# Two stretches of 64-row TensorE work per loop step instead of four, with the order of all engines changed to match

**Trace summary.** The page is one execution under the profiler, slowest core; times in us unless marked ns, Lnnn a source line. Parts: engine busy times, 40 slices in busy tenths (PEclk is TensorE's granted clock), DMA queues, the critical chain, the costliest instruction groups (busy, mean ns, idle before and its releaser), DMA issues. The chain is left out here.

```text
span 3514.9 us, 176150 instructions
## 1 busy us (share of the span) xinstructions
PE 3236.4 (92%) x74420; PEld 2379.6 (68%) x74420; DVE 2651.8 (75%) x4448; ACT 2632.5 (75%) x4161; POOL 2958.4 (84%) x1763
## 2 busy tenths in 40 slices
PE   3670689999999999999999999999999999999994
PEld 1550467777777777777777777777777777777773
DVE  6565567777777777777777777777777777777776
ACT  3442368888888888888888888888888888888874
POOL 0321589999999999999999999999999999999991
PEclk8555799999999999999999999999999999999996
DMA  0004011111211111211111211111111112111111
GB/s 27 2 4 160 15 51 33 33 36 30 54 52 35 34 32 36 69 36 32 34 35 38 68 30 36 33 32 50 56 36 31 34 34 53 36 30 36 33 33 55
DMA packets 97446, 139.93 MB, mean 40 GB/s; under 512 B 31984, under 2 KB 41584, under 8 KB 96112
## 3 DMA queue, kind: packets, MB, share of 16 engines
q1 hardware_dynamic: 91680, 133.70, 15.0%
q10 hardware_dynamic: 5712, 5.49, 0.5%
HBM read 30.82 MB, written 4.19 MB: 10 GB/s over the span
## 5 line engine op out<-in xcount | busy, mean ns | idle before, releaser
L498 PE MATMUL R<-wqkv,xt 128*128 (+1 forms) x2304 | 1109.9, 605 | 13.5 <-POOL xt L806 6.6
L498 PEld LDWEIGHTS R<-wqkv,xt 128*128 128x128 f32 x2304 | 394.4, 191 | 309.8 <-issue 282.3
L811 POOL TENSOR_TENSOR rotated_q<-normed_q,scaled_tables 128x1024 f32<-128x1024 f32 x192 | 454.2, 2366 | 141.1 <-issue 120.2
L813 POOL TENSOR_TENSOR normed_q<-normed_q,scaled_tables 128x1024 f32<-128x1024 f32 x192 | 455.7, 2373 | 15.0
L822 POOL TENSOR_TENSOR rotated_k<-rotated_k,normed_k 128x1024 f32<-128x1024 f32 x192 | 452.7, 2358 | 15.1
L820 POOL TENSOR_TENSOR normed_k<-normed_k,scaled_tables 128x1024 f32<-128x1024 f32 x192 | 454.9, 2369 | 0.0
L818 POOL TENSOR_TENSOR rotated_q<-rotated_q,normed_q 128x1024 f32<-128x1024 f32 x192 | 454.6, 2367 | 0.0
L816 POOL TENSOR_TENSOR rotated_k<-normed_k,scaled_tables 128x1024 f32<-128x1024 f32 x192 | 453.4, 2361 | 0.0
L551 PEld LDWEIGHTS b<-attn_out_t,wo 128*128 128x128 f32 x3072 | 374.0, 192 | 90.9 <-issue 90.9
L551 PE MATMUL b<-attn_out_t,wo 128*128 128x128 f32 x3072 | 375.1, 275 | 0.3 <-issue 0.3
L698 ACT ACTIVATE attn_out_t<-R 128x1024 f32<-128x1024 f32 x192 | 196.9, 1026 | 207.2 <-PE R L510 207.2
(11 more groups left out here) (275 smaller groups left out, 6893.1 us busy)
## 6 DMA issues: line engine op xcount, KB each, us to landing
values_ring<-values_raw SPq DMA_DIRECT2D x1536, 64.0 KB, 2.0
wqkv<-in_Wqkv SPq DMA_DIRECT2D x6, 1536.0 KB, 6.7
wo<-in_Wo SPq DMA_DIRECT2D x6, 512.0 KB, 4.0
keys_t<-in_zeros SPq DMA_DIRECT2D x5, 512.0 KB, 3.9
w<-in_W ACTq DMA_DIRECT2D x1, 2304.0 KB, 13.3
Y<-in_hidden SPq DMA_DIRECT2D x1, 2048.0 KB, 7.3
memory_res<-in_hidden SPq DMA_DIRECT2D x8, 256.0 KB, 2.8
x_mid<-Y SPq DMA_DIRECT2D x8, 256.0 KB, 2.0
```

Source lines behind the costliest of these rows:

```text
L498: mm = pe.matmul(region[:, 512 * h:512 * h + 512], x_tile[:, par, :], wf[:, bass.ds(o, 512)], start=True, stop=True)
L811: pool.tensor_tensor(Q4(rotated_q[:, :]), swapped(normed_q[:, :]), table(1), ALU.mult).then_inc(s["q_sin"], 1)
L813: pool.tensor_tensor(Q4(normed_q[:, :]), Q4(normed_q[:, :]), table(0), ALU.mult).then_inc(s["q_cos"], 1)
```

**Old kernel.**

| what | value |
|---|---|
| time, median of 3 runs (range) | 3518.82 us (3514.95 to 3522.54) |
| the profiled execution: its own time, its span | 3516.77 us, 3514.9 us |
| PE, POOL, ACT, DVE busy over the span | 92%, 84%, 75%, 75% |
| start of the variance matmul in two successive steps | 2000.01 us, 2015.75 us |
| granted TensorE clock in the loop | 1.00 |

**Task.**

```python
# each layer, DIM = 128, HEADS = 16, DIM_HEAD = 64, WINDOW = 32, INNER = 1024
q, k, v = split(x @ Wqkv, 3)                      # 128 -> 3 * 1024
q, k = l2norm(q) * qs, l2norm(k) * ksc            # per head
q = q * cos * scale + rotate_half(q) * sin * scale
k = k * cos / scale + rotate_half(k) * sin / scale
sim = einsum(q, [k of the window before, k of this window]) * 8.0, masked
x = x + shift(softmax(sim) @ v) @ Wo
xn = layernorm(x)
a, gate = split(xn @ W1 + b1, 2)                  # 341 each, padded to 384
x = x + shift((a * gelu(gate)) @ W2 + b2)
```

**Patch.** TensorE's order in a step becomes: Wo (n-4), probability transposes (n-3), q transposes (n-2), W2 (n-6), W1 gate half (n-5), k transposes (n-2), attention products (n-3), masks and scores (n-2), attention-output transposes (n-3), centring (n-4), q projection (n), W1 hidden half (n-5), variance (n-4), k and v projections (n). So the 64-row work stands in two places: probabilities and q, and then k, products, scores and attention output. The pipeline is one tile deeper for part of the FFN. The PSUM regions change places (q projection and products in R0, k projection and scores in R4, the three other transposes and v in R2, W1 in b6, Wo in b6's end). Of the users of a region only the first one listed in `free` is waited for; the waits whose value is computed in registers for values, masks and cleared keys stand right behind Wo's matmuls.

The other engines are put in a matching order. ScalarE: q squares, variance log and rstd, exp, k squares, q's norm, v copy, copies of the transposed probabilities and q, k's norm, copy of the transposed k, GELU, copy of the transposed attention output, centred squares. VectorE: q sums, mid norm, q clamp, sums of probabilities, q norm, k sums, first residual, k clamp, second residual, k norm, attention norm, row maxima and subtraction, activation product. Their instructions keep their sizes and counts. GpSimd's tables get two slots and are made a step earlier. SyncE's transfers are the same in number and size, with some issued in another place. TensorE and GpSimd, in their new order (removed lines are left out, they stand above):

```diff
+        def table(slot, i):
...
+            def free(l, *users):
+                for name, t in users:
+                    if here(t, l):
+                        wait(pe, name, t, l)
+                        return
             def body(n, par, l=None):
+                if here(n - 4, l):
+                    pe.wait_ge(wo_in, loaded(n - 4))
+                    free(l, ("activations_made", n - 6))
+                    wait(pe, "attn_in_sbuf", n - 4, l)
+                    for p in range(PAIRS):
+                        mm = pe.matmul(b6[:, 384:512], wo[:, p * DIM:(p + 1) * DIM], attn_out_t[:, p, :],
+                                       start=(p == 0), stop=(p == PAIRS - 1))
+                    mm.then_inc(s["attn_projected"], 1)
                 if here(n - 3, l):
+                    pe.wait_ge(s["values_by_key"], (n - 2) * (16 * 2 * B))
+                if here(n - 2, l) and par == 0:
+                    pe.wait_ge(s["keys_cleared"], loaded(n - 2))
+                    pe.wait_ge(s["mask_in"], layer(n - 2) * 32 + (window(n - 2) + (NW - 1)) // NW * 16 + 16)
+                if here(n - 3, l):
+                    free(l, ("values_in_sbuf", n - 1), ("variance_logged", n - 5), ("attn_in_sbuf", n - 4))
+                    wait(pe, "exps_made", n - 3, l)
+                    transposes(R2, probs[:, :, :, :].rearrange("p c a k -> p (c a k)"), "probs_transposed")
+                if here(n - 2, l):
+                    free(l, ("q_normed", n - 1), ("attn_normed", n - 4))
+                    wait(pe, "q_rotated", n - 2, l)
+                    transposes(R0, rotated_q, "q_transposed")
+                if here(n - 6, l):
+                    pe.wait_ge(w2_in, loaded(n - 6))
+                    wait(pe, "activations_made", n - 6, l)
+                    if here(n - 5, l):
+                        wait(pe, "mid_normed", n - 5, l)
                     else:
+                        pe.wait_ge(s["x_ready"], n - 7 + NW + 1)
                     for c in range(HC):
                         mm = pe.matmul(b7[:, 384:512], w2[:, c * DIM:(c + 1) * DIM], activated[:, c, :],
                                        start=(c == 0), stop=(c == HC - 1))
                     mm.then_inc(s["ffn_projected"], 1)
+                if here(n - 5, l):
+                    pe.wait_ge(s["w1_in"], loaded(n - 5))
+                    if not here(n - 6, l):
+                        wait(pe, "mid_normed", n - 5, l)
+                    free(l, ("mid_added", n - 4), ("activations_made", n - 6))
                     for c in range(HC):
+                        mm = pe.matmul(b6[:, c * P:(c + 1) * P], w1_now[:, (HC + c) * P:(HC + c + 1) * P], normed_mid[:, :],
                                        start=True, stop=True)
                     mm.then_inc(s["gate_made"], 1)
                 if here(n - 2, l):
+                    wait(pe, "k_rotated", n - 2, l)
+                    free(l, ("probs_in_sbuf", n - 3), ("values_in_sbuf", n - 1))
+                    transposes(R2, rotated_k, "k_transposed")
+                if here(n - 3, l):
+                    if not here(n - 2, l):
+                        wait(pe, "probs_in_sbuf", n - 3, l)
+                    free(l, ("q_in_sbuf", n - 2), ("q_normed", n - 1), ("attn_normed", n - 4))
                     pe.sem_inc(s["attn_issued"], 1)
...
                             o = a * (INNER // 2) + p * DH
                             for b in range(B):
                                 t = slice(b * WIN, (b + 1) * WIN)
+                                mm = pe.matmul(R0[t, o:o + DH], probs_t[q, p, t], values_ring[q, b, p * DH:(p + 1) * DH],
                                                start=True, stop=True)
                     mm.then_inc(s["attn_made"], 1)
+                if here(n - 2, l):
+                    mask = mask_now[:, :] if par == 0 else maskb[:, 2 * HS:3 * HS]
+                    free(l, ("k_normed", n - 1), ("maxima_subtracted", n - 3))
+                    if not here(n - 3, l):
+                        wait(pe, "q_in_sbuf", n - 2, l)
+                    wait(pe, "k_in_sbuf", n - 2, l)
+                    pe.sem_inc(s["mask_issued"], 1)
+                    for a in range(2):
+                        q = slice(64 * a, 64 * a + 64)
+                        pe.matmul(R4[:, a * HS:(a + 1) * HS], spreadb[q, :], mask[q, :], start=True, stop=False, skip_group_check=True)
...
+                                mm = pe.matmul(R4[t, a * HS + p * K2:a * HS + (p + 1) * K2], queries_t[q, p, t], keys_t[q, :, p, t],
+                                               start=False, stop=True, skip_group_check=True)
+                    mm.then_inc(s["scores_made"], 1)
                 if here(n - 3, l):
+                    if not here(n - 2, l):
+                        wait(pe, "probs_in_sbuf", n - 3, l)
+                    wait(pe, "attn_normed", n - 3, l)
+                    transposes(R2, attn_out, "attn_transposed")
+                if here(n - 4, l):
+                    if l or n - 6 >= 0:
+                        pe.wait_ge(s["x_ready"], n - 6 + NW + 1)
+                    else:
+                        free(l, ("mid_normed", n - 5))
+                    wait(pe, "mid_added", n - 4, l)
+                    pe.matmul(b7[:, 0:P], center[:, :], MS[:, :, bass.ds(window(n - 4) * WIN, WIN)],
                               start=True, stop=True).then_inc(s["mid_centred"], 1)
                 if here(n, l):
+                    pe.wait_ge(wqkv_in, loaded(n))
+                    wait(pe, "x_copied", n, l)
+                    if not here(n - 3, l):
+                        free(l, ("q_in_sbuf", n - 2), ("q_normed", n - 1))
+                    project(n, par, 0, R0, "queries_made")
+                if here(n - 5, l):
+                    wait(pe, "gelu_made", n - 5, l)
                     for c in range(HC):
+                        mm = pe.matmul(b6[:, c * P:(c + 1) * P], w1_now[:, c * P:(c + 1) * P], normed_mid[:, :],
                                        start=True, stop=True)
                     mm.then_inc(s["hidden_made"], 1)
+                if here(n - 4, l):
+                    free(l, ("attn_in_sbuf", n - 3), ("variance_logged", n - 5))
+                    wait(pe, "mid_squared", n - 4, l)
+                    pe.matmul(R2[:, 0:P], ones[:, :], centred_squares[:, :], start=True, stop=True).then_inc(s["variance_made"], 1)
+                if here(n, l):
+                    free(l, ("maxima_subtracted", n - 2), ("k_normed", n - 1))
+                    project(n, par, 1, R4, "keys_made")
+                    free(l, ("variance_logged", n - 4), ("attn_in_sbuf", n - 3), ("k_in_sbuf", n - 2), ("values_in_sbuf", n - 1))
+                    project(n, par, 2, R2, "values_made")
...
+                t, tp = n - 1, 1 - par
                 if here(n, l):
+                    wait(pool, "values_made", n - 2, l)
                     pool.wait_ge(s["x_ready"], n + 1)
                     pool.tensor_copy(tokens(x_tile[:, par, :]), XS[:, :, bass.ds(window(n) * WIN, WIN)]).then_inc(s["x_copied"], 1)
                 if here(t, l):
                     wait(pool, "k_transposed", t - 1, l)
                     wait(pool, "k_normed", t, l)
+                    pool.tensor_tensor(Q4(rotated_k[:, :]), swapped(normed_k[:, :]), table(tp, 3), ALU.mult).then_inc(s["k_sin"], 1)
                     wait(pool, "q_cos", t, l)
                     pool.tensor_tensor(rotated_q[:, :], rotated_q[:, :], normed_q[:, :], ALU.add).then_inc(s["q_rotated"], 1)
                     wait(pool, "k_sin", t, l)
+                    pool.tensor_tensor(Q4(normed_k[:, :]), Q4(normed_k[:, :]), table(tp, 2), ALU.mult).then_inc(s["k_cos"], 1)
+                if here(n, l):
+                    w = window(n)
+                    pool.tensor_tensor(scaled_tables[:, par, :].rearrange("p (c s d) -> p c s d", s=2, d=HALF),
+                                       qf[:, bass.ds(layer(n) * (4 * DH), 4 * DH)].rearrange("p (c s d) -> p c s d", s=2, d=HALF),
+                                       tab[:, bass.ds(w * (4 * HALF), 4 * HALF)].rearrange("p (c d) -> p c d", d=HALF)
+                                       .unsqueeze(2).to_broadcast([P, 4, 2, HALF]), ALU.mult).then_inc(s["tables_scaled"], 1)
+                if here(t, l):
                     wait(pool, "k_cos", t, l)
                     pool.tensor_tensor(rotated_k[:, :], rotated_k[:, :], normed_k[:, :], ALU.add).then_inc(s["k_rotated"], 1)
+                if here(n, l):
+                    wait(pool, "tables_scaled", n, l)
+                    wait(pool, "q_transposed", n - 1, l)
+                    wait(pool, "q_normed", n, l)
+                    pool.tensor_tensor(Q4(rotated_q[:, :]), swapped(normed_q[:, :]), table(par, 1), ALU.mult).then_inc(s["q_sin"], 1)
+                    wait(pool, "q_sin", n, l)
+                    pool.tensor_tensor(Q4(normed_q[:, :]), Q4(normed_q[:, :]), table(par, 0), ALU.mult).then_inc(s["q_cos"], 1)
...
```

(187 more changed lines are left out.)

49 lines of the change are left out of this document (2 added, 47 removed).

**Forecast.** TensorE bounds the step until GpSimd binds at about 15.15 us. Savings of 0.58 and 0.1 us less 0.1 to 0.2 us were netted at some 0.45 us; 3518.8 - 86 (192 steps) + 5 gives about 3437, predicted 3435, range 3390 to 3505 us.

**After the run.** Faster: a run takes 0.62% less time than it did.

| what | before | after |
|---|---|---|
| time, median (range) | 3520.64 us over 4 runs (3514.95 to 3522.54) | 3497.56 us over 4 runs (3496.25 to 3500.75) |
| ratio to before | | 0.9938, 95% interval 0.9921 to 0.9956 |
| the profiled execution: its own time, its span | 3516.77 us, 3514.9 us | 3500.75 us, 3499.0 us |
| PE, POOL, ACT, DVE busy over the span | 92%, 84%, 75%, 75% | 92%, 84%, 76%, 74% |

The account below looks back on a forecast made before the run.

Parts of the forecast that it names:

- The stretches of 64-row work: TensorE's order: four stretches become two, removing two entries of about 0.20 us and two returns of 0.09 us, 0.58 us per step.
- The waits: On TensorE, waits taken away or moved behind Wo may save another 0.1 us, since they cost issue time and not data.
- The tight handoffs: Keys' transposes and copy before scores, products normed within scores, GpSimd's late x copy for q projection: cost 0.1 to 0.2 us per step.
- a deeper head and tail: At the kernel's start and end: one step deeper, with thin steps, giving about 5 us back.
- The bound: In the loop TensorE sets the step, until GpSimd's own work of about 15.15 us binds; TensorE would come to about 15.1 us.
- The rival: GpSimd-TensorE handoff closes a loop longer than the step; step grows 0.25 us, about 3565 us; chance of slower 0.14.

**Why the prediction was right in direction and wrong in size.**

The forecast was 3435 us, with a range down to 3390 and up to 3505 us; the kernel took 3497.56 us against 3520.64 us (ratio 0.9938, interval 0.9921 to 0.9956). The direction was right and the time lies within the range, but the gain came to about 23 us where 85 had been forecast.

**The main cause is a cost that the forecast left out.** The forecast had no term for SyncE's transfers: the change leaves their number and size as they were, and so they stood as free. The change put the attention products ahead of the scores, and the products release the eight transfers that bring a tile's values into the ring. Their issues so moved from the projections onto the score matmuls, which grew from 1.385 to 1.669 us. With the transfers held back until the scores were done, and nothing else altered, the scores took 1.416 us, the step fell from 15.607 to 15.355 us and the kernel took 3457.82 us (ratio to the kernel before 0.9835, interval 0.9819 to 0.9851). Conversely, four such transfers added over the scores of the old order brought that from 3516.3 to 3569.87 us. So 0.252 us per step, about 40 us of the time, went to the new place of the transfers.

**The stretches of 64-row work: the mechanism was right, its size too large.** The forecast took 0.20 us for each entry into 64-row work, read from W2 (the FFN's second matrix), and 0.09 us for each return, read from q's transposes; that is 0.58 us for two stretches, and another 0.1 us for waits moved or left out. The groups that lost an edge gained 0.45 us together: the q projection 0.10, the k projection 0.10, W2 0.09, the W1 gate half 0.10, the q transposes 0.05 us. So the term was mis-sized, and both readings had a part in it. W2 stood between two 64-row stretches, so its 0.20 us over W1's hidden half, as many matmuls without such neighbours (0.866 against 0.667 us), held a return as well as an entry. After the change W2 has 64-row work only ahead of it and the gate half only after it, and they take 0.772 and 0.764 us, about 0.10 us over the hidden half each. And the 0.09 us of a return did not come back in the transposes. Sixteen of them take 0.55 us where masks or more transposes follow; q's, still followed by 128-row work, fell to 0.590 us only. The keys', which the attention products now follow, still take 0.638 us (0.641 before): the products have 64 rows too, but the trace lists them as 64*32 and the transposes as 64*128, and the 0.09 us stays at the passage between the two. The attention output's transposes stayed as well (0.644 and 0.643 us). A stretch taken away was worth 0.22 us, not 0.29 us. The Trainium skill, "TensorEngine Tiling (Array Packing)", Tiling Modes, says that a change of tiling mode drains TensorE; it gives no time, and the 0.10 us per edge here fits it.

**The waits.** No separate 0.1 us for them can be seen: all groups outside the five above and the products, masks and scores kept their length within 0.004 us. The kernel with only the waits moved was not tried, so a part of the 0.45 us may be theirs, and no run shows the term by itself.

**The tight handoffs** were put at 0.1 to 0.2 us per step. With the transfers out of the way, products, masks and scores are 1.416 + 0.320 + 1.416 us against 1.402 + 0.309 + 1.385 us, 0.056 us longer, and no other group grew. The keys' copy ended at 2009.31 us in the profiled step of the changed kernel, and the masks started at 2009.58 us; this handoff, which looked the tightest, did not bind. What the 0.056 us is, no run shows.

**The sum, redone:** -0.45 + 0.06 + 0.25 = -0.14 us per step, as measured between the median steps, 15.746 and 15.607 us. Without the transfers' cost it is -0.39 us, near the forecast's -0.45 us, but partly by luck: a gain put too high by 0.23 us stood beside handoffs put too high by 0.04 to 0.14 us, and the forecast's own terms, 0.58 + 0.1 less 0.1 to 0.2 us, give 0.48 to 0.58 us and not 0.45. The 192 steps would give 27 us and the time fell by 23 us; the rest agrees with the 5 us counted for a deeper head and tail, but is smaller than the interval of the measurement.

**The bound was right.** GpSimd idled 0.57 us before its first rotary pass in the changed kernel, as it had 0.59 us before, so the step was TensorE's. The rival, in which GpSimd and TensorE wait for each other in every step, did not come about. In the kernel with the transfers held back it still idled 0.35 us.

**What to carry to other kernels.**

When an order changes, follow each transfer to the wait that releases it and see over which work its issue now falls; here the same transfers showed no cost under a projection and 0.25 us per step over the score matmuls. A wait on a later event of the same step is then worth trying; it took 40 us off here. One issue instead of several may do too: a single one with all the rows, just ahead of the scores, cost nothing. When the price of a switch is read from a group with a switch at both ends, it holds both. And a price seen in a group comes back only if the new neighbour takes it away: for the keys' transposes, moved from 128-row to other 64-row work, it did not.

**What was not expected of the hardware.**

Transfers issued over scores and products slowed these matmuls, also where TensorE never touches the data (the extra transfers), and neither bytes nor rows mattered: four issues of 32 rows each and four of one row each both raised scores and products of a shown step from 2.78 to 3.11 us, while one issue of all 128 rows, just ahead of the scores, left them at 2.79 us (the last two in one execution each). Weight loads paused along with the matmuls, at a granted clock of 1.00, and other work under the same transfers showed no loss: in the changed kernel the q projection, with issues over it, took 1.714 us, as much as half of the k and v projections without (3.436 us for both), and the sixteen transposes of the attention output took 0.643 us, under an issue for nearly their whole length, against 0.644 us before, where the last of the eight issues reached over their first half. What the issues and TensorE's supply have in common stays open; no run here shows it.
